# Moving the negated mean times inverse deviation from GpSimd to VectorE in the layer norms of two attention stages

### Which function is being tuned?

```python
def _layernorm(x, axis=-1, eps=1e-05):
    m = jnp.mean(x, axis=axis, keepdims=True)
    v = jnp.var(x, axis=axis, keepdims=True)
    return (x - m) / jnp.sqrt(v + eps)
...
    x = x + jnp.tanh(g_xattn[0]) * _L0_xattn_ref(_layernorm(x, axis=-1), ctx_1024, ctx_1024, ...)
    x = x + jnp.tanh(g_ffn[0]) * _L0_ffn_ref(_layernorm(x, axis=-1), ...)
    x = x + jnp.tanh(g_xattn[1]) * _L1_xattn_ref(_layernorm(x, axis=-1), ctx_1024, ...)
    x = x + jnp.tanh(g_ffn[1]) * _L1_ffn_ref(_layernorm(x, axis=-1), ...)
```

### Which lines change?

GpSimd keeps the two operations that make `rstd` and drops the two that make `shift`. VectorE makes `shift` with one operation: in a step behind the low half of bank use (TURN, 3), in the opening behind the low half of the query weights for tile 0, and behind the four low halves of the first transposes for tile 1. It waits there for GpSimd's `rstd`, and ScalarE's activation now waits for VectorE.

```diff
--- before.py
+++ after.py
@@ -343,7 +343,7 @@
         SUM = {(XT, 0): (0,), (OUT, 0): (1,), (OUT, 1): (2,), (OUT, 3): (3,)}
         STATS = {(QT, 0): (0, 1), (QT, 1): (2,), (QT, 2): (3,)}
         NORM = {(TURN, 5): (0,), (TURN, 6): (1,), (PV, 3): (2, 3)}
-    MEAN = (TURN, 1)
+    MEAN, SHIFT = (TURN, 1), (TURN, 3)
 
     def placed(table, plan):
 
@@ -491,15 +491,11 @@
                                inv[:, i, :].unsqueeze(2).to_broadcast([P, HEADS, KEYS]),
                                ALU.mult).then_inc(prob_ready, 1)
 
-        def norm_terms(t):
+        def norm_rstd(t):
             pool.wait_ge(norm_chain, (SUB + 1) * (t + 1))
             pool.tensor_tensor(rstd[:, :], mean_var[:, :, 1], eps[:, :], ALU.add).then_inc(rstd_done, 1)
-            pool.wait_ge(rstd_done, 3 * t + 1)
+            pool.wait_ge(rstd_done, 2 * t + 1)
             pool.tensor_tensor(rstd[:, :], rstd[:, :], minus_half[:, :], ALU.pow).then_inc(rstd_done, 1)
-            pool.wait_ge(rstd_done, 3 * t + 2)
-            pool.tensor_tensor(shift[:, :], mean_var[:, :, 0], rstd[:, :], ALU.mult).then_inc(rstd_done, 1)
-            pool.wait_ge(rstd_done, 3 * t + 3)
-            pool.tensor_tensor(shift[:, :], zero[:, :], shift[:, :], ALU.subtract).then_inc(norm_ready, 1)
 
         def last_norm_scale(t):
 
@@ -531,8 +527,8 @@
                                    op).then_inc(f_scaled, 1)
 
         def opening():
-            norm_terms(0)
-            norm_terms(1)
+            norm_rstd(0)
+            norm_rstd(1)
             for i in range(SUB):
                 normalise(0, 0, i)
             if final:
@@ -542,7 +538,7 @@
             if final and s.has_last:
                 last_norm_scale(s.u - 1)
             if s.has_w:
-                norm_terms(s.u + 2)
+                norm_rstd(s.u + 2)
             if final:
                 pool.wait_ge(res_loaded[s.par], 16 * (s.pair + 1))
                 pool.tensor_tensor(res[:, s.par], res[:, s.par],
@@ -658,6 +654,11 @@
                 last = dve.bn_aggr(mean_var[:, i, :], stats[:, i, :])
             last.then_inc(norm_chain, 1)
 
+        def norm_shift(t):
+            dve.wait_ge(rstd_done, 2 * t + 2)
+            dve.scalar_tensor_tensor(out=shift[:, :], in0=mean_var[:, :, 0], scalar=-1.0,
+                                     in1=rstd[:, :], op0=ALU.mult, op1=ALU.mult).then_inc(norm_ready, 1)
+
         def softmax_shift(v, par, pair, i):
 
             dve.wait_ge(score_full, SUB * v + i + 1)
@@ -729,9 +730,11 @@
         def opening():
             norm_stats(0, 0, 1)
             weights_lo(0, wq_hl)
+            norm_shift(0)
             norm_stats(1, 1, 1)
             for k, (kind, a) in enumerate(OPENING):
                 if k == 4:
+                    norm_shift(1)
                     dve.wait_ge(small_in, 16 if final else 32)
                 lo_half(kind, a, k, k + 1)
             if not final:
@@ -762,6 +765,8 @@
                 else:
                     hi = hi + 1
                     lo_half(kind, a, k, hi)
+                if s.has_w and (kind, a) == SHIFT:
+                    norm_shift(s.u + 2)
                 for i in sums[kind, a] if s.has_v else ():
                     softmax_sum(s.u + 1, v_par, i)
                 for i in STATS.get((kind, a), ()) if s.has_w else ():
```

### What did one profiled run look like?

The page is one execution under the profiler, slowest core; times in us unless marked ns, Lnnn a source line. Parts: engine busy times, 40 slices in busy tenths (PEclk is TensorE's granted clock), DMA queues, the critical chain, the costliest instruction groups (busy, mean ns, idle before and its releaser), DMA issues.

```text
span 2251.6 us, 28907 instructions
## 1 busy us (share of the span) xinstructions
PE 2137.7 (95%) x10308; PEld 1790.6 (80%) x10308; DVE 1010.5 (45%) x1678; ACT 902.2 (40%) x1341; POOL 907.1 (40%) x795
## 2 busy tenths in 40 slices
PE   4899999999999999999999999999999995799995
PEld 3688887888888888888788888888888884688884
DVE  4788887433332332332222322222222123899985
ACT  3444544423232232222444444444444443355452
POOL 1222123400000000005565575665665761378785
PEclk8899999999999999999999999999999997899997
DMA  7222241420220201203543443443443443121312
GB/s 264 63 84 80 69 134 73 169 84 1 75 75 0 75 34 40 75 0 76 159 136 110 139 154 113 144 146 106 149 130 109 153 120 129 57 62 62 120 43 75
DMA packets 112708, 218.75 MB, mean 97 GB/s; under 512 B 36456, under 2 KB 36985, under 8 KB 112380
## 3 DMA queue, kind: packets, MB, share of 16 engines
q1 hardware_dynamic: 103452, 191.03, 26.9%
q0 software_dynamic: 9184, 26.76, 3.4%
HBM read 177.88 MB, written 39.88 MB: 97 GB/s over the span
## 4 chain that ended last, share of the span: by engine, by line
PE 87%; DVE 5%; POOL 2%; DMA 2%; issue 1%; ACT 1%; SPq 0%; DVEq 0%; POOLq 0%
PE bank L119 16%; PE bank L121 16%; PE bank L120 16%; PE pair L120 11%; PE pair L119 11%; PE pair L121 11%; PE bank L843 2%; POOL order L1138 1%; PE pair L1396 1%; PE bank L788 1%; DMA x_tiles<-x 1%; DVE a_top L670 1%; DVE a_mass L677 1%; DVE a_prob L672 1%; DVE a_stats L652 0%
## 5 line engine op out<-in xcount | busy, mean ns | idle before, releaser
L1082 DVE TENSOR_TENSOR ml_h<-pair,ml_h 128x512 fp32r<-128x512 f32 (+1 forms) x272 | 183.7, 675 | 966.5 <-ACT pair L1230 964.5
L1230 ACT ACTIVATE ml_h<-pair,ml_b 128x512 fp32r<-128x512 f32 (+1 forms) x272 | 184.0, 677 | 874.5 <-PE pair L121 874.5
L119 PE MATMUL bank<-ml_w,ml_h 128*128 128x512 f32 x1056 | 415.2, 393 | 4.0 <-DVE ml_h L1082 4.0
L119 PE MATMUL pair<-xt,ml_w 128*128 128x512 f32 (+1 forms) x1088 | 417.0, 383 | 0.0
L121 PE MATMUL pair<-xt,ml_w 128*128 128x512 f32 (+1 forms) x1088 | 416.9, 383 | 0.0
L120 PE MATMUL pair<-xt,ml_w 128*128 128x512 f32 (+1 forms) x1088 | 416.9, 383 | 0.0
L121 PE MATMUL bank<-ml_w,ml_h 128*128 128x512 f32 x1056 | 412.0, 390 | 0.0
L120 PE MATMUL bank<-ml_w,ml_h 128*128 128x512 f32 x1056 | 412.0, 390 | 0.0
L1074 POOL TENSOR_TENSOR ml_w<-ml_stage,ml_w 128x1024 fp32r<-128x1024 f32 x160 | 383.8, 2399 | 0.0
L119 PEld LDWEIGHTS pair<-xt,ml_w 128*128 128x128 f32 x1088 | 204.7, 188 | 40.6
L120 PEld LDWEIGHTS pair<-xt,ml_w 128*128 128x128 f32 x1088 | 204.7, 188 | 40.4
(11 more groups left out here) (172 smaller groups left out, 3329.2 us busy)
## 6 DMA issues: line engine op xcount, KB each, us to landing
ml_stage<-w_all SPq DMA_DIRECT2D x160, 512.5 KB, 3.6
x_tiles<-x SPq DMA_DIRECT2D x24, 1024.0 KB, 5.7
a_res<-x SPq DMA_DIRECT2D x16, 1024.0 KB, 7.7
ml_other<-w_all SPq DMA_DIRECT2D x32, 256.5 KB, 5.9
ml_res<-x SPq DMA_DIRECT2D x8, 1024.0 KB, 5.6
x1s<-ml_res SPq DMA_DIRECT2D x8, 1024.0 KB, 4.3
x<-a_res SPq DMA_DIRECT2D x7, 1024.0 KB, 4.4
out<-a_res SPq DMA_DIRECT2D x7, 1024.0 KB, 4.5
```

The lines of the kernel that those rows point to most:

```text
L119: pe.matmul(out, w[0], x[1], start=start, stop=False)
L1082: dve.tensor_tensor(h_hl[:, j % 2, 1, 0:n], hid_bank[j % 2][:, 0:n], h_hl[:, j % 2, 0, 0:n].bitcast(F32), ALU.subtract).then_inc(hid_ready, 1)
L1230: last = act.activation(dst, hid_bank[j % 2][:, 0:n], ACT.Relu, bias=b1[:, j:j + 1])
```

### How fast was the old version?

| | us |
|---|---|
| median of 3 runs (lowest to highest) | 2252.66 (2251.73 to 2253.34) |
| time of the profiled execution | 2253.34 |
| span of the profiled execution | 2251.6 |
| TensorE busy | 2137.7 (95%) |
| VectorE busy | 1010.5 (45%) |
| ScalarE busy | 902.2 (40%) |
| GpSimd busy | 907.1 (40%) |
| granted TensorE clock, mean | 0.978 |

### Did it help?

Slower: a run takes 0.88% more time than it did.

The changed kernel takes 2271.28 us (median of 4 runs, 2269.15 to 2273.47) against 2252.19 us for the kernel before on the same chip: a ratio of 1.0088, 95% interval 1.0069 to 1.0105. It is slower by 0.9%, some 19 us. The profiled execution has a span of 2270.3 us, 18.7 us more than before.

A forecast was written before the change was run, and what follows sets the result against it. The prediction took TensorE to bound the steady steps, so the steps give 0; the openings, where TensorE idles, give +0.1 and -0.3, in sum -0.2 us. It forecast 2252.4 us, between 2249.8 and 2255.0.

The forecast's parts named there:

- TensorE bounds the steady steps, and GpSimd's two small operations were hidden there: Steady steps: TensorE is busy 95% of the span, so dropping two GpSimd operations of about 0.2 us each gains nothing.
- In the steps VectorE wouldn't have to wait for the inverse deviation: Steps: inverse deviation ready at 1985.50 us, before the low half of (TURN, 3) ends on VectorE at about 1986.1.
- The price of the new operation, 0.15 us, put into a gap of 0.22 us: Steps: VectorE's new 128x4 operation costs 0.15 us, like the small copy, and fits 0.22 us of idling before the next low half.
- The sum for the steps: All steps together: the moved shift was forecast to change the time by 0.
- The strongest way to the slower side: Late steps, VectorE 92% busy: 13 shifts each delay TensorE's next low half 0.3 us, giving 2256.6 us; no separate chance given.
- The openings: Before the first tile is normed, TensorE idle: +0.1 us first opening, -0.3 second, 0 for tile 1 of either; sum -0.2.

### Why was the prediction wrong?

The main cause first. The shift made on VectorE is an operation with two tensor inputs that both lie in SBUF, and in the second attention it is issued while GpSimd's 128x2048 add runs. VectorE is then held until that add ends: 4.04 us rather than 0.15 us in each of five steps, 2.16 us in the one ahead of them. VectorE's next low half is late by that much, TensorE waits 2.33 us for it in each of the five, and these steps take 41.4 to 43.0 us instead of 38.5 us. Adding just this operation to the kernel before, its output unused, took 2270.38 us against 2253.7 us; holding GpSimd's add until VectorE had made the shift took 2253.72 us, and making the shift with operations that have one tensor input, and the inverse deviation as a per-row scalar, 2253.74 us.

**TensorE bounds the steady steps, and GpSimd's two small operations were hidden there: right.** From 2000 to 2100 us TensorE had been busy all the time. With GpSimd's add held until the shift is made, the changed kernel, which has these two operations no more, takes 2253.72 us, the time of the kernel before.

**In the steps VectorE wouldn't have to wait for the inverse deviation: right.** In the step read (1986 us) it was ready 0.5 us before VectorE came to use it. The one semaphore wait of the new operation that the profile lists is 1.2 us, in the second opening, where TensorE was idle anyway.

**The price of the new operation, 0.15 us, put into a gap of 0.22 us: this step failed.** The price is that of the operation alone, and it holds for 11 of the 17 (median 155 ns). The other six run beside GpSimd's add and last 2.2 to 4.0 us. The price came from a copy with one input that ran while GpSimd was idle; neither the number of inputs in SBUF nor what GpSimd does at that moment was asked. The sum for the steps, forecast as 0, measured 17.9 us in five of them and 0.8 us in the one ahead.

**The evidence was in the forecast's own rows, read for one place only.** In the first opening of the kernel before, a GpSimd operation on 128x4 took 2.31 us rather than 0.2 us, as long as VectorE's 128x2048 subtract (2.29 us), whose two inputs are both in SBUF. The forecast used that row to place the end of the shift and didn't ask what rule it obeyed. There VectorE came first and GpSimd was held. The trace of the kernel before has the other order too, GpSimd first and VectorE held, in the feed-forward stage. VectorE multiplies x by the gate rows (128x512, both inputs in SBUF): the first time in 0.68 us, the second, beside GpSimd's weight subtract that began 0.04 us earlier, in 2.90 us:

```profile
457.49 0.68 DVE L1274 CUSTOM_DVE_ANT_0 ml_product<-x_tiles,ml_gate_rows 128x512 f32<-128x512 f32 x1
...
458.22 2.90 DVE L1274 CUSTOM_DVE_ANT_0 ml_product<-x_tiles,ml_gate_rows 128x512 f32<-128x512 f32 x1
...
458.18 2.39 POOL L1074 TENSOR_TENSOR ml_w<-ml_stage,ml_w 128x1024 fp32r<-128x1024 f32 x1
```

That is the order in which the two engines meet in the steps. The timeline of the kernel before also shows what isn't held. While GpSimd's 4.62 us add runs there from 2000.07, VectorE's operation of the very same kind with one input in PSUM (`bank`) and one in SBUF takes its usual 0.74 us:

```profile
2001.22 0.74 DVE L702 SCALAR_TENSOR_TENSOR a_res<-bank,gate,a_res 128x512 f32<-128x512 f32 x1
...
2000.07 4.62 POOL L554 TENSOR_TENSOR a_res<-a_res,a_normed 128x2048 f32<-128x2048 f32 x1
```

So VectorE's 92% busy share in these steps was no warning, and no comfort: each of its operations there has at most one tensor input in SBUF, and the new one was the first with two.

The Trainium skill, page "SBUF — State Buffer", section "Who interferes with whom", states this as a rule: a VectorE instruction with two SBUF inputs contends with a GpSimd instruction that reads SBUF, one with at most one SBUF input doesn't (outside the two-port modes), and whichever is issued second blocks entirely until the first is done. The runs agree where they bear on it: with two SBUF inputs 0.15 us alone, 4.04 us beside a 4.56 us add and 0.78 us beside a 1.3 us one; with one, 0.20 us each beside the add. What a two-port mode or a GpSimd operation that only writes SBUF would do here isn't shown.

**The strongest way to the slower side: the path was right, the cause and the size were not.** It had each of the 13 shifts made in steps delay the next low half by 0.3 us, as more work on a busy VectorE, for 2256.6 us. The delays did run over that low half to TensorE, but they came from the hold: six, of 2.2 to 4.0 us. The seven in the first attention were never held, as GpSimd ran nothing at that moment.

**The openings, -0.2 us, with +0.1 in the first, -0.3 in the second and 0 for the second tile of each: about right, and far too small to matter.** In the second the norm started 0.36 us sooner after the power than before (0.24 against 0.60 us), where 0.3 us was forecast; in the first it started 0.11 us after VectorE's weight subtract, where it had been 0.09 us. For the second tile it started 0.5 us later than before, counted from the first transposes' low halves (0.6 us was forecast), and TensorE's projection that follows those low halves didn't move. (The kernel before less 0.2 us is 2252.5 us; the forecast's 2252.4 us is a slip of rounding.)

How the 17.9 us of the five steps come about: TensorE's waits for the held low half are 2.33 us in each, 11.7 us in all. The three steps in which the granted clock stayed at 1.00 are 2.9 to 3.2 us longer than before (in them TensorE is also busy for 39.1 to 39.4 us rather than 38.5). The two with the clock at 1.2 GHz for a while (0.66 granted from 1991 to 1996 us, 0.72 from 2075 to 2080 us) are 4.4 and 4.5 us longer. By these rows some 3 us of the 18 go to the clock; this is an estimate read from the traces, and no run separates that part.

### What carries over to other kernels?

Before moving small work between VectorE and GpSimd, look at what the other engine runs at that moment. Here an operation of 0.15 us with both inputs in SBUF took what was left of its neighbour's 4.56 us. Give such an operation one tensor input and a per-row scalar for the other, order the neighbour behind it, or cut the neighbour: each of these three brought the kernel back to the time before. And where a row's duration doesn't fit its size, on either engine, suspect a hold: look for an operation of the other engine that covers it, and ask where else the two will meet.

### What did the runs show of the hardware?

A held operation is counted as busy, not as idle: in the held steps no wait for GpSimd appears in VectorE's rows, and in the view by line it is the maximum (4047 ns against a median of 155 ns) that gives it away. The hold ends with the one GpSimd operation that is running, even when GpSimd's next follows at once (0.78 us of 5.05 us). An operation with one tensor input and a per-row scalar from a column in SBUF wasn't held: the 24 that ran beside GpSimd's add took 202 to 205 ns, the 44 others 200 to 212 ns. TensorE's clock fell after two of the five waits of 2.33 us and not after the other three: granted 0.66 in 1991 to 1996 us and 0.72 in 2075 to 2080 us, but 1.00 in 2033 to 2038 us.
